# Values of chunks 2 and 3 computed at steps 22/23 and 30/31 of the attention loop, in the output bank that is idle there

**Profile.** One profiled execution on the slowest core, in us unless ns is written; L12 is line 12 of the kernel. 1 busy time (PEld: TensorE's weight loads), 2 busy tenths in 40 slices (PEclk: granted clock), 3 DMA queues, 4 the chain that ended last, 5 costly groups with the idle time before them and its releaser, 6 DMA issues.

```text
span 171.6 us, 3688 instructions
## 1 busy us (share of the span) xinstructions
PE 150.7 (88%) x1312; PEld 76.3 (44%) x1312; DVE 141.4 (82%) x236; ACT 133.4 (78%) x249; POOL 83.4 (49%) x135
## 2 busy tenths in 40 slices
PE   7878769979979899899979899888789999998992
PEld 7654235523433344333323333332225876785870
DVE  8776997776989999977999887994653999968992
ACT  8489873795879799977999978999779774797640
POOL 8339948246528344554437541226200474536660
PEclk9999995796999999999999999999999999999999
DMA  4867461527302263722022021030120210010103
GB/s 113 188 251 223 131 184 36 155 72 209 102 0 69 65 173 112 209 74 63 0 69 63 6 75 49 8 101 27 63 61 0 83 43 2 0 61 0 61 4 122
DMA packets 15336, 14.28 MB, mean 83 GB/s; under 512 B 2718, under 2 KB 14422, under 8 KB 15318
## 3 DMA queue, kind: packets, MB, share of 16 engines
q1 hardware_dynamic: 13910, 13.12, 25.5%
q0 software_dynamic: 1408, 0.93, 2.1%
HBM read 4.34 MB, written 3.15 MB: 44 GB/s over the span
## 4 chain that ended last, share of the span: by engine, by line
PE 43%; DVE 17%; ACT 15%; issue 12%; POOL 6%; DMA 5%; SPq 0%; DVEq 0%; POOLq 0%; ACTq 0%
PE bank L722 11%; ACT p_exp L1016 11%; PE bank L635 8%; DVE neg_max L1165 7%; POOL gated_lo L538 5%; PE bank L701 5%; DMA q_stack<-max_rows 4%; PE bank L607 2%; PE bank L593 2%; PE bank L666 2%; PE bank L675 2%; PE bank L772 2%; PE bank L582 1%; DVE k_stack L1075 1%; PE bank L773 1%
## 5 line engine op out<-in xcount | busy, mean ns | idle before, releaser
L1165 DVE TENSOR_REDUCE neg_max<-bank 128x2 f32<-128x512 f32 x128 | 81.7, 686 | 10.3 <-PE bank L635 9.7
L1016 ACT ACTIVATE p_exp<-bank 128x512 f32<-128x512 f32 x128 | 69.2, 594 | 11.9 <-PE bank L701 10.9
L722 PE MATMUL bank<-p_exp,v_all 128*25 128x256 f32 x512 | 41.2, 396 | 0.5
L635 PE MATMUL bank<-k_stack,q_stack 62*128 62x256 bf16 x256 | 26.2, 282 | 7.1 <-DVE neg_max L1165 4.7
L538 POOL TENSOR_TENSOR gated_lo<-rs,gated_hi 128x512 fp32r<-128x512 f32 x14 | 18.4, 1312 | 26.4 <-ACT gated_hi L1045 25.0
L701 PE MATMUL bank<-q_stack,k_stack 64*128 64x256 bf16 x256 | 25.4, 273 | 5.4 <-ACT p_exp L1016 4.4
L515 POOL DMA_DIRECT2D q_stack<-max_rows x32 | 17.7, 555 | 20.5 <-ACT max_rows L965 15.7
L635 PEld LDWEIGHTS bank<-k_stack,q_stack 62*128 62x128 bf16 x256 | 8.4, 95 | 33.9 <-DVE neg_max L1165 29.4
L701 PEld LDWEIGHTS bank<-q_stack,k_stack 64*128 64x128 bf16 x256 | 11.3, 96 | 13.8 <-ACT p_exp L1016 7.8
L722 PEld LDWEIGHTS bank<-p_exp,v_all 128*25 128x25 f32 x512 | 9.5, 102 | 15.8 <-issue 8.1
L499 POOL CAST max_parts<-neg_max 128x16 bf16<-128x16 f32 x16 | 3.1, 196 | 26.2 <-DVE neg_max L1165 26.2
(11 more groups left out here) (116 smaller groups left out, 223.3 us busy)
## 6 DMA issues: line engine op xcount, KB each, us to landing
q_stack<-parts SPq DMA_DIRECT2D x18, 128.0 KB
k_stack<-parts SPq DMA_DIRECT2D x18, 128.0 KB
o_rows<-o_sb SPq DMA_DIRECT2D x8, 256.0 KB, 2.1
o_den<-o_rows SPq DMA_DIRECT2D x8, 128.0 KB, 3.2
o_num<-o_rows SPq DMA_DIRECT2D x8, 128.0 KB, 3.1
out_t<-o_num SPq DMA_DIRECT2D x8, 128.0 KB, 1.9
back<-back_w SPq DMA_DIRECT2D x1, 832.0 KB, 9.0
x_sb<-x_t SPq DMA_DIRECT2D x3, 256.0 KB, 7.0
```

Source lines behind the costliest of these rows:

```text
L635: mm = nc.tensor.matmul(scores[r][:, t * N:(t + 1) * N], q_stack[rows, c % STACKS, g, at + t * 128:at + (t + 1) * 128], k_stack[rows, c % ...
L722: mm = nc.tensor.matmul(bank[32 * j:32 * j + V_WINDOW, 6 + b % 2, half * N:(half + 1) * N], v_all[:, b, t, :, :].rearrange("p h w -> p (h ...
L1016: nc.scalar.activation(p_exp[:, u % 4, par, :, :], bank[:, RING + v % RING, :].rearrange("p (t q) -> p t q", t=KT), ACT.Exp, scale=D ** -0 ...
L1165: nc.vector.tensor_reduce(out=neg_max[:, k % 2, :, par, g], in_=bank[:, n % RING, :].rearrange("p (t k) -> p t k", t=KT), axis=AX.X, op=AL ...
```

**Timings so far.**

| What | Value |
|---|---|
| time, median of 3 runs | 170.61 us (169.98 to 170.78) |
| span of the profiled execution | 171.6 us |
| PE / PEld busy | 150.7 us (88%) / 76.3 us (44%) |
| DVE busy | 141.4 us (82%) |
| ACT busy | 133.4 us (78%) |
| POOL busy | 83.4 us (49%) |
| chain that ended last | PE 43%, DVE 17%, ACT 15%, issue 12%, POOL 6%, DMA 5% |

**Reference program.**

```python
def _ref(x, c, attention_mask, ...):
    x = x + _attention(_adaln(x, c, ...), attention_mask, qkv_w, proj_w, proj_b)
    x = x + _mlp(_adaln(x, c, ...), mlp_w1, mlp_b1, mlp_w2, mlp_b2)
    return x

def _attention(x, attention_mask, qkv_w, proj_w, proj_b):
    q, k, v = ...                                   # x @ qkv_w.T, 16 heads of 8
    attn = jnp.einsum('bhnd,bhmd->bhnm', q, k) * HEAD_DIM ** (-0.5)
    attn = jnp.where(attention_mask[:, None, None, :] == 0, -jnp.inf, attn)
    ...
    p = jax.nn.softmax(attn, axis=-1)
    out = jnp.einsum('bhnm,bhmd->bhnd', p, v)...
    return out @ proj_w.T + proj_b
```

**Patch.** Values of chunks 2 and 3 leave p = 5 and p = 7. Chunk 2 is computed in two halves, at p = 22 and 23, in bank 6, and chunk 3 at p = 30 and 31 in bank 7, after P times V of the same position. ScalarE's copies move from the opening to behind the exponentials of units 15 and 23. The query of the last piece moves from p = 8 to p = 7 and its bank waits for the copy of chunk 1; the turning of the maxima that follows in the same bank waits for the late copy.

```diff
-V_BANKS = [6, 7, 7, 5]
+V_BANKS = [6, 7, 6, 7]
-PRE_Q = (-1, -1, 1, 4, 8)
+PRE_Q = (-1, -1, 1, 4, 7)
-PRE_V = (-1, 3, 5, 7)
+PRE_V = (-1, 3)
+LATE_V = (-1, -1, 22, 30)
...
                 if e == 4:
-                    pe.wait_ge(s_v_out, 3)
+                    pe.wait_ge(s_v_out, 2)
...
-            def values(c):
+            def values(c, tiles):
...
-                if c == 2:
-                    pe.wait_ge(s_v_out, 2)
-                if c == 3:
-                    pe.wait_ge(s_rest[0], 4)
-                for t in range(0, CH, C):
+                if c >= BC and tiles[0] == 0:
+                    pe.wait_ge(s_turned, LATE_V[c] // 4 - RING_TURNS)
+                for i in tiles:
+                    t = i * C
                     mm = nc.tensor.matmul(bank[:, V_BANKS[c], t:t + C], h[:, c % 2, t:t + C],
                                           qkv_w[:, 2 * C:3 * C], start=True, stop=True)
-                mm.then_inc(s_v, 1)
+                if tiles[-1] == CH // C - 1:
+                    mm.then_inc(s_v, 1)
...
                     if k % 2:
                         pe.wait_ge(s_turned, k - RING_TURNS)
+                    for c in range(BC, NC):
+                        if k == LATE_V[c] // 4:
+                            pe.wait_ge(s_v_out, c + 1)
...
                 if u == 1:
-                    pe.wait_ge(s_v_out, NC)
+                    pe.wait_ge(s_rest[0], NP - 1)
...
                     if quad == 0 and b % BC == 0:
                         pe.wait_ge(s_zeros, b // BC + 1)
+                        pe.wait_ge(s_v_out, b // BC + 1)
...
-                    if p == PRE_V[e - 1]:
-                        values(e - 1)
+                if p == PRE_V[1]:
+                    values(1, range(4))
...
                 if u >= LAG:
                     p_times_v((u - LAG) // 2, (u - LAG) % 2)
+                for c in range(BC, NC):
+                    if p in (LATE_V[c], LATE_V[c] + 1):
+                        first = 2 * (p - LATE_V[c])
+                        values(c, range(first, first + 2))
...
             first_part_k(3)
-            values(2)
             fill_q(2)
-            values(3)
             first_part_q(4)
...
                     if u == turn_position(k) - LEAD:
                         turned(k)
+                for c in range(BC, NC):
+                    if u == LATE_V[c] + 1 - LEAD:
+                        values(c)
```

More of the change, by code:

```diff
@@ L805, in _ @@
             mean_square(2)
-            values(0)
+            values(0, range(4))
             mean_square(3)
```

**Outcome.** The edit cost 1.8% of the run time.

| | before | after |
|---|---|---|
| time, median of 6 runs | 170.69 us (169.98 to 170.95) | 173.45 us (173.24 to 175.27) |
| ratio | | 1.018, 95% interval 1.0146 to 1.0214 |
| span of the profiled execution | 171.6 us | 171.5 us (its own time 173.4 us) |
| mean granted clock in it | 0.970 | 0.979 |

The change made the kernel 2.8 us slower between the medians. The two profiled spans are equal, and that is the first thing to read here: in every run that has both, the time is 1.8 to 2.0 us above the span (173.4 and 171.5 us here), so runs of 170.7 us have spans near 168.9 us. The page of before shows an execution 2.7 us longer than the kernel's timed ones.

What follows compares the result with a forecast made beforehand. TensorE was taken as the limit in the opening, and VectorE's unbroken maxima where the values arrive. 170.6 us less 2.3 us early gain plus 1.6 us late cost made 169.9 us, range 168.4 to 171.3 us.

Steps and rivals of the forecast that it cites:

- TensorE is the limit: Opening, 26 to 36 us: TensorE busy all 10.0 us, so removing 3.73 us of values matmuls gives back 2.3 us.
- The late halves cost 1.3 us: Positions 22, 23, 30 and 31: four halves of values take 1.7 us of TensorE, of which 1.3 us was counted.
- The mechanism: Where values arrive: VectorE runs maxima without a break, one bank ahead of TensorE; a late score tile is a gap.
- 0.43 us for a half: Late positions: each half costs about 0.43 us, since 512 columns of the same product take 0.86 us at full clock.
- The ring of three score banks: Late positions: a little of each half is hidden in the ring, part of counting 1.3 us instead of 1.7 us.
- The two halves ahead of a wait for the turned maxima's DMA: Half steps at 22 and 23 lie ahead of that wait, a reason to count 1.3 us, not 1.7 us.
- the forecast for the whole late part: Where values arrive: 1.3 us for the halves and 0.3 us for chunk 3's copy, together 1.6 us given back.
- ScalarE's late copy costs 0.3 us: Chunk 3's copy of 0.64 us, just ahead of the logarithm of chunk 0's sums, was counted at 0.3 us.
- The way to slower: Opening: emptier TensorE stays longer at low clock, early gain under 1 us, about 171.6 us; chance of slower 0.15.

**Why the prediction was wrong.**

The main cause of the measured 2.8 us: four half-chunks of values were put into a stretch where VectorE's maxima run without a gap, and each makes a gap of 0.5 us in them, 2.1 us in the trace. With the late matmuls and copies added alone to the kernel before, it took 1.8 us more (172.69 against 170.88 us). The opening returned none of it: with the values left out altogether, so that only the early half of the change is there, the kernel took 0.7 us more (171.59 against 170.88 us). Together this makes 2.5 of the 2.8 us; by the ratios it is 1.2% and 0.5% of 1.8%. The prediction was 169.9 us, with a range up to 171.3 us; the kernel took 173.45 us.

- "TensorE is the limit" in the opening, which gives 2.3 us back. This is the step that failed. It rested on one execution in which the granted clock was at its lower level, 1.2 GHz, for much of the time from 26 to 34 us, and PE was busy all the time. The span of that execution was 171.6 us, while the timed runs of 170.7 us have spans near 168.9 us, because the time is 1.8 to 2.0 us above the span wherever both are known. Profiled again, the kernel before had a span of 167.8 us, full clock in the opening and VectorE working 9.1 of 10 us from 26 to 36 us. Beside that execution the changed kernel reached the start of the outputs only 0.3 us sooner (12.01 against 12.30 us, counted from the time when the first four positions' maxima were done). The warning was in the prediction's own material: a profiled span longer than the measured time.
- A busy TensorE was taken for a limiting one. In the repeated profile, at full clock, it was busy 4.82 of 5 us from 26 to 31 us, and after the change 2.96 us, with VectorE at 4.63 us in both. The values of chunk 3 did lie on the chain of waits with 1.09 us, but with them gone VectorE became the limit almost at once. The Trainium skill, Perfetto Trace Analysis, section Identifying the Most-Contended Engine, says that the busy share of matmuls is not a good measure of how close one is to the roofline, because pipelined instructions look smaller in the trace, and names the busy share of weight loads in its place. In the profile that the prediction read, matmuls were busy 5.00 of 5 us from 26 to 31 us and weight loads 2.46 us, so this trace agrees.
- The late halves cost 1.3 us, of 1.7 us of TensorE time. The mechanism was right (VectorE is only one bank ahead, so a late score tile is a gap in its maxima) and the size too small: the four gaps are 2.1 us. 0.43 us for a half is half of one product of 512 columns, 0.86 us of the chain of waits; the two products of 128 columns that a half really is, each with weights of its own, take 0.64 us of the chain. The score matmuls of one position and the next are 1.25 us apart in the kernel before (they start at 52.58 and 53.83 us) and 1.78 us apart across a half in the changed one (54.23 and 56.01 us). The ring of three score banks took up very little: 0.5 us of gap for each half. The two halves ahead of a wait for the turned maxima's DMA were no cheaper than the others: 0.51 and 0.53 us in both places. With the copies, the forecast for the whole late part was 1.6 us, and the late part alone measured 1.8 us between the medians, so this step is not what put the prediction out of its range.
- ScalarE's late copy costs 0.3 us. The chain after the change has 0.56 us of it, and late copies alone made 172.08 us of a kernel with 171.59 us, 0.5 us with overlapping intervals. In the changed kernel the four gaps behind the halves already make up the 2.1 us, which leaves next to nothing for the copies. The size is not settled, and it decides nothing.
- The way to slower was named: an emptier TensorE stays at the low clock, 171.6 us. Its direction came true, but by more than it allowed, and its mechanism is not shown. The profiled execution of the changed kernel had the full clock from 26 to 36 us. It had 0.70 from 36 to 41 us, but so had (with 0.66) the kernel before with only the late part added, whose TensorE is not emptier. What is shown is that the missing matmuls cost time: with the values left out altogether the kernel took 171.59 us, and with only their matmuls put back in the opening 170.66 us, about 0.9 us less and no more than the kernel before (170.96 us beside it).
- Not looked at: the query of the last piece, which moved from position 8 to 7. With the values out and the query back at 8 the kernel took 175.38 us at a mean granted clock of 0.941 to 0.960. In a kernel emptied like this the move is worth 3.8 us between the medians. What it did in the changed kernel itself was not measured.

What stays open: how the missing matmuls cost their 0.9 us. In the one traced execution without values the clock fell in the opening (0.78 mean from 26 to 31 us), and TensorE waited 1.60 us for a DMA at 58 us. Beside the trace with the matmuls put back, 0.3 us of difference lies where the clock fell and 2.2 us where it waited for DMAs. But the mean clock of its timed runs, 0.97 to 0.99, is hardly under that of before, and waits of this kind differ between executions. No run separated the two.

**What to carry to other kernels.**

Check the profiled span against the timed runs before reading a limit from it; if it is longer than they allow, take the stage's limit from another execution. Work that hides beside an engine which is nearly always busy, two or three positions ahead of need, is worth next to nothing when removed. In a loop where a ring of three banks feeds that engine, every insertion of 0.6 us on the producer shows up almost whole (0.5 us here). An idle bank is room to put a result, not time to compute it.

**What the runs showed of the hardware.**

- Less work on TensorE can lengthen a kernel by its clock. With the values of chunks 2 and 3 taken out and the query left at position 8, as in the kernel before, the granted clock was 0.50 from 31 to 41 us, and the score matmuls of a position took 0.61 us where they take 0.39 us at full clock. The kernel took 175.38 us against 170.96 us. The clock fell at 28 us, behind idle stretches of TensorE of no more than 0.92 us. With the values' matmuls in place and the query at 7, TensorE was busy 4.82 of 5 us from 26 to 31 us at a clock of 1.00. The idle stretches alone do not tell when it falls: the changed kernel had the same ones there (0.92 and 0.85 us) and kept the full clock up to 36 us. The Trainium skill, TensorE: Matmul & The Clock Gate, section A second HAM failure mode: psum-queue depth-cycling, tells of a kernel whose TensorE idles briefly between groups of matmuls often enough to swing between the two clock levels. The run at 0.50 agrees, and the changed kernel's opening shows that such short idling need not do it.
- Where the low level falls differs between executions of one kernel: the kernel before had it from 26 to 34 us in one execution (span 171.6 us) and nowhere in another (167.8 us).
- The turned maxima's DMA took from 2.68 to 4.19 us to land in the chains of waits (52.82 to 55.50 us before, 53.77 to 57.96 us with the values left out), at the same position of the loop, with the DMA engines busy 35% and 29% of the time meanwhile. The longer one is the 1.60 us wait.
